# Attention-expert mixture: gates before the products, or behind them, by token tile

### What is the reference?

```python
rw = _gating(hidden_states, sim_matrix, gates)      # softmax over the active of 16 experts
q = jnp.einsum('bte,bted->btd', rw, jnp.einsum('btc,ecd->bted', hidden_states, q_proj))
k = jnp.einsum('bte,bted->btd', rw, jnp.einsum('btc,ecd->bted', hidden_states, k_proj))
v = jnp.einsum('bte,bted->btd', rw, jnp.einsum('btc,ecd->bted', hidden_states, v_proj))
...
attn = jnp.einsum('bqk,bkd->bqd', jax.nn.softmax(scores, axis=-1), v)
mixed = attn[:, :, None, :] * rw[..., None]
return jnp.einsum('bted,edc->btc', mixed, o_proj)
```

### Which lines change?

Tokens now lie on partitions in the products. For each of 8 token tiles (128 tokens) and each pair of experts, TensorE multiplies the ungated states by the weights of both experts (q, k, v: 384 columns, three matmuls of high and low parts). The gate of a token is then a scalar per partition: of the even pairs ScalarE scales each expert's 192 columns into a ring and GpSimd adds them up; of the odd pairs VectorE scales and adds in one instruction. GpSimd joins the two sums. The output side does the same: ungated attended values times the output weights (now split in high and low, 64 rows for each of two experts), gated behind the product, in 16 rounds. The gate transposes and broadcasts are gone. The weights that are split grow from 49 x 64 to 64 x 64 columns, in 6 parts for 5. The key blocks of attention 4 and the cast of the integers move on GpSimd from the mixture into attention 2; the residual of the last batch of attention 2 moves into the mixture; one load of expert weights (moe2a) moves to the end of attention 4's scores.

Cut to its core:

```diff
+            # TensorE
+            def gated3(n):
+                t, k = divmod(n, PAIRS3)
+                if k == 0 and t % 2 == 0:
+                    pe.wait_ge(sig["hT"], 3 * B + t // 2 + 1)
+                    pe.wait_ge(sig["h3_lo"], t // 2 + 1)
+                if n >= 4:
+                    pe.wait_ge(sig["z_dve"], n - 3) if n % 2 else pe.wait_ge(sig["z_act"], n - 2)
+                a, c = slice(t * P, (t + 1) * P), slice(k * 6 * D1, (k + 1) * 6 * D1)
+                o = bank(ZBANK3 + n % 4)[:, 0:6 * D1]
+                mm(o, hThi3[:, a], W3hi[:, c], start=True, stop=False)
+                mm(o, hThi3[:, a], W3lo[:, c], start=False, stop=False)
+                mm(o, hTlo3[:, a], W3hi[:, c], start=False, stop=True).then_inc(sig["z_even" if n % 2 == 0 else "z_odd"], 1)
...
+            def outputs3(r):
...
+                for i, (a, o) in enumerate(((aThi, O3hi), (aThi, O3lo), (aTlo, O3hi))):
+                    m0 = mm(bank(k), a[lo, t // 2, q], o[lo, c], start=(i == 0), stop=(i == 2))
+                    m1 = mm(bank(k + 1), a[up, t // 2, q], o[up, c], start=(i == 0), stop=(i == 2))
...
             def mixture3():
-                    if i < UNITS3:
-                        mm(bank(4 + i % 2), rows32[:, e:e + 1].broadcast_to([P, P]), gT3[:, p * HALF:(p + 1) * HALF],
-                           start=True, stop=True).then_inc(sig["bc_mm"], 1)
-                        for o, a in ((bank(2 + p), e * 3 * D1), (bank(6 + p), e * 3 * D1 + 2 * D1)):
-                            a = slice(a, a + P)
-                            mm(o, qkv3hi[:, a], Hhi[v % 3], start=(e == 0), stop=False)
-                            mm(o, qkv3hi[:, a], Hlo[v % 3], start=False, stop=False)
-                            m = mm(o, qkv3lo[:, a], Hhi[v % 3], start=False, stop=(e == E1 - 1))
+                for n in range(SLOTS3 + ROUNDS3):
+                    r = n - SLOTS3
+                    if n < SLOTS3:
+                        gated3(n)
+                    else:
+                        outputs3(r)
...
+            # ScalarE, for the even n, q = 0 and 1
+                    A(Z3[:, v % RING3, :], PS[:, ZBANK3 + n % 4, q * 3 * D1:(q + 1) * 3 * D1], ACT.Identity,
+                      scale=G16[:, t, e:e + 1]).then_inc(sig["z_act"], 1)
...
+            # VectorE, for the odd n, q = 0 and 1
+                    if v % PAIRS3 == 0:
+                        dve.wait_ge(sig["z_act"], v + 1)
+                        if t >= 2:
+                            dve.wait_ge(sig["v3_set"], t - 1)
+                    else:
+                        dve.wait_ge(sig["z_dve"], v)
+                    stt(o, PS[:, ZBANK3 + n % 4, q * 3 * D1:(q + 1) * 3 * D1], G16[:, t, e:e + 1],
+                        Z3[:, v % RING3, :] if v % PAIRS3 == 0 else o, ALU.mult, ALU.add).then_inc(sig["z_dve"], 1)
...
             # VectorE, before
-                    tt(XE[:, i % 2, :], PS[:, 4 + i % 2, :], hT[:, p * HALF:(p + 1) * HALF], ALU.mult)\
-                        .then_inc(sig["xe_set"], 1)
-                    tt(heads(mixT[:, i % 4, :], T), heads(PS[:, 4 + i % 2, :], T), ab, ALU.mult)\
-                        .then_inc(sig["mix_set"], 1)
...
             # GpSimd
-                tt(Hlo[i % 3], XE[:, i % 2, :], Hhi[i % 3].bitcast(F32), ALU.subtract).then_inc(sig["xe_lo"], 1)
+                    a = Z3[:, (n - 1) % RING3, :] if k == 2 else sumP3
+                    tt(sumP3, a, Z3[:, n % RING3, :], ALU.add).then_inc(sig["z_sum"], 1)
...
+            for t in range(NT):
+                sums3(t)
+            for t in range(NT):
+                outs3(t)
...
+                    a = Y3[:, (n - 1) % RING3, :] if k == 2 else outP3
+                    tt(outP3, a, Y3[:, n % RING3, :], ALU.add).then_inc(sig["y_sum"], 1)
...
             # GpSimd, in attention 2
             for k in range(len(W3)):
                 pool.wait_ge(sig["w3_hi"], k + 1)
+                tt(W3lo[:, part3(k)], w2place[:, part3(k)], W3hi[:, part3(k)].bitcast(F32), ALU.subtract)\
                     .then_inc(sig["w3_lo"], 1)
+                if k < B:
+                    key_block4(k)
+            cast_ints()
```

More of the change, by code:

```diff
@@ L332, in turn_bank, with turns3 @@
             return {0: 6, 0.5: 4, 1: 6}.get(s, 0) + b % 2
[L334 to L341, removed]
+        def turns3(n, what):
+            found = []
+            for b in range(B):
+                at = (TURNS3 if b < B - 1 else LAST3)[what]
+                found += [b if len(at) == 1 else 2 * b + j for j in range(len(at)) if n == 2 * b * PAIRS3 + at[j]]
+            return found
         def part3(k):
-            n = (E1 * 3 + 1) * D1
+            n = E1 * 4 * D1
             return slice(k * n // len(W3), (k + 1) * n // len(W3))
@@ L396, in rsqrt, with key_block4 @@
                     tt(rstd[:, t], vareps[:, t], half_neg[:, 0:2], ALU.pow).then_inc(sig["ln_rstd"], 1)
[L398 to L403, removed]
+            def key_block4(b):
+                a = kT[:, 1, b * KEYS:(b + 1) * KEYS].unsqueeze(1).broadcast_to([P, H, KEYS])
+                tt(heads(kblk[4][:, b, :], KEYS), a, hm.unsqueeze(2).broadcast_to([P, H, KEYS]), ALU.mult)\
+                    .then_inc(sig["kblk4_set"], 1)
@@ new lines, in low_states3, with sums3 @@
+            def low_states3(b):
+                pool.wait_ge(sig["hT"], 3 * B + b + 1)
+                a = slice(b * T, (b + 1) * T)
+                tt(hTlo3[:, a], hT[:, a], hThi3[:, a].bitcast(F32), ALU.subtract).then_inc(sig["h3_lo"], 1)
+            def sums3(t):
+                for k in range(2, PAIRS3):
+                    n = t * PAIRS3 + k
+                    pool.wait_ge(sig["z_act"], n + 1)
+                    if k > 2:
+                        pool.wait_ge(sig["z_sum"], t * (PAIRS3 - 2) + k - 2)
+                    elif t:
+                        pool.wait_ge(sig["v3_set"], t)
+                    a = Z3[:, (n - 1) % RING3, :] if k == 2 else sumP3
+                    tt(sumP3, a, Z3[:, n % RING3, :], ALU.add).then_inc(sig["z_sum"], 1)
+                pool.wait_ge(sig["z_sum"], (t + 1) * (PAIRS3 - 2))
+                pool.wait_ge(sig["z_dve"], (t + 1) * PAIRS3)
+                if t >= 2:
+                    pool.wait_ge(sig["qkT_mm"], t - 1)
+                d = sumD3[:, t % 2, :]
+                tt(qk3[:, t % 2, :], sumP3[:, 0:2 * D1], d[:, 0:2 * D1], ALU.add).then_inc(sig["qk_sum"], 1)
+                v = [x[:, 2 * D1:].unsqueeze(1).broadcast_to([P, 2, D1]) for x in (sumP3, d)]
+                tt(v3d[:, t // 2, t % 2, :].rearrange("p (k d) -> p k d", k=2), v[0], v[1], ALU.add)\
+                    .then_inc(sig["v3_set"], 1)
@@ new lines, in outs3 @@
+            def outs3(t):
+                b, j = divmod(t, 2)
+                for k in range(2, PAIRS3):
+                    n = t * PAIRS3 + k
+                    pool.wait_ge(sig["y_act"], n + 1)
+                    if k > 2:
+                        pool.wait_ge(sig["y_sum"], t * (PAIRS3 - 2) + k - 2)
+                    elif t:
+                        pool.wait_ge(sig["mix_set"], t)
+                    a = Y3[:, (n - 1) % RING3, :] if k == 2 else outP3
+                    tt(outP3, a, Y3[:, n % RING3, :], ALU.add).then_inc(sig["y_sum"], 1)
+                pool.wait_ge(sig["y_sum"], (t + 1) * (PAIRS3 - 2))
+                pool.wait_ge(sig["y_dve"], (t + 1) * PAIRS3)
+                if j == 0 and b >= 2:
+                    pool.wait_ge(sig["resid"], 3 * B + b - 1)
+                tt(out3[:, b % 2, j * C:(j + 1) * C], outP3, outD3[:, t % 2, :], ALU.add).then_inc(sig["mix_set"], 1)
@@ L925, in attend3 @@
                 for k in range(j + 1):
-                    m = mm(bank(k2)[:, cols][:, j * P:(j + 1) * P], v3d[:, b, k, :],
-                           PT3[:, t % 2, k * P:(k + 1) * P], start=(k == 0), stop=(k == j))
+                    m = mm(bank(ABANK3)[:, a:a + P], v3d[:, b, k, :], PT3[:, t % 2, k * P:(k + 1) * P],
+                           start=(k == 0), stop=(k == j))
                 m.then_inc(sig["a3_mm"], 1)
[L930 to L939, removed]
@@ L941, in mixture3 @@
-            def mixture3():
[L942 to L950, removed]
-                pe.wait_ge(sig["w3_lo"], len(W3))
[L952 to L955, removed]
+            def outputs3(r):
+                t, half = divmod(r, 2)
+                pe.wait_ge(sig["a3_lo"], t // 2 + 1)
+                if r >= 2:
+                    pe.wait_ge(sig["y_dve"], 4 * (r - 1))
+                    pe.wait_ge(sig["y_act"], 4 * (r - 1))
+                else:
+                    pe.wait_ge(sig["z_dve"], SLOTS3)
+                    pe.wait_ge(sig["z_act"], SLOTS3)
+                c, q = slice(half * HALF, (half + 1) * HALF), slice(t % 2 * P, (t % 2 + 1) * P)
+                k = ZBANK3 + r % 2 * 2
+                lo, up = slice(0, D1), slice(D1, 2 * D1)
+                for i, (a, o) in enumerate(((aThi, O3hi), (aThi, O3lo), (aTlo, O3hi))):
+                    m0 = mm(bank(k), a[lo, t // 2, q], o[lo, c], start=(i == 0), stop=(i == 2))
```

(165 more changed lines are left out.)

270 lines of the change are left out of this document (92 added, 178 removed).

### What did one profiled run look like?

How to read it: one execution, slowest core, us unless ns; L and a number is a source line. 1 busy time by engine, 2 the same in 40 slices (tenths; PEclk the granted TensorE clock), 3 DMA queues, 4 the chain that set the end, 5 groups by cost and what they waited for, 6 DMA issues and landing times.

```text
span 522.7 us, 7124 instructions
## 1 busy us (share of the span) xinstructions
PE 437.0 (84%) x2386; PEld 330.0 (63%) x2386; DVE 338.5 (65%) x870; ACT 248.8 (48%) x528; POOL 235.9 (45%) x206
## 2 busy tenths in 40 slices
PE   4777998889899889628798986978887999888897
PEld 3656886568688445416586665944454598646696
DVE  5687464858894478674853849777755600699943
ACT  1575766556576468402234332025553377144441
POOL 1345987967778433214575565044420000234520
PEclk9797999999999989866999999889997899899889
DMA  8500000000000470000000000030000000000001
GB/s 350 236 1 0 2 1 2 0 0 2 0 2 0 165 321 1 1 0 2 1 1 1 0 1 0 2 112 0 1 3 0 0 1 2 0 2 0 1 1 40
DMA packets 2195, 16.39 MB, mean 31 GB/s; under 512 B 368, under 2 KB 1008, under 8 KB 1264
## 3 DMA queue, kind: packets, MB, share of 16 engines
q1 hardware_dynamic: 2160, 15.94, 7.7%
HBM read 15.42 MB, written 0.52 MB: 30 GB/s over the span
## 4 chain that ended last, share of the span: by engine, by line
PE 41%; POOL 22%; DVE 21%; issue 11%; ACT 3%; DMA 1%; POOLq 0%; DVEq 0%; ACTq 0%
POOL rounded_scores L448 8%; PE banks L828 5%; POOL pair L448 4%; POOL rounded_probsT L448 4%; PE banks L835 2%; PE banks L976 2%; PE banks L977 2%; PE banks L978 2%; DVE smax L1891 2%; DVE ln_h L1605 2%; PE banks L1034 2%; PE banks L1085 2%; PE banks L1093 2%; DVE ln_stats L1589 2%; POOL ln_rstd L396 1%
## 5 line engine op out<-in xcount | busy, mean ns | idle before, releaser
L396 POOL TENSOR_TENSOR ln_rstd<-ln_var_eps,half_neg 128x2 f32<-128x2 f32 x32 | 22.5, 703 | 138.3 <-DVE ln_var_eps L1594 138.2
L1823 DVE TENSOR_TENSOR scores<-region,banks 128x512 f32<-128x512 f32 x64 | 43.7, 684 | 40.8 <-ACT region L1446 18.3
L1446 ACT ACTIVATE region<-banks 128x512 f32<-128x512 f32 x68 | 40.7, 599 | 34.5 <-PE banks L739 31.4
L1361 ACT ACTIVATE scores<-scores 128x512 f32<-128x512 f32 x48 | 30.3, 630 | 55.2 <-DVE scores L1892 34.0
L448 POOL TENSOR_TENSOR rounded_scores<-scores,rounded_probsT 128x512 fp32r<-128x512 f32 x32 | 42.3, 1324 | 11.1 <-ACT rounded_probsT L1453 11.0
L835 PEld LDWEIGHTS banks<-in_first,scores 128*128 128x128 f32 x192 | 25.1, 150 | 32.6 <-issue 15.2
L1623 DVE SCALAR_TENSOR_TENSOR in_first<-banks,tanh_gain,in_first 128x256 f32<-128x256 f32 x32 | 15.2, 475 | 39.7 <-PE banks L1116 29.2
L1496 ACT CAST rounded_probsT<-scores 128x512 fp32r<-128x512 f32 x32 | 19.8, 620 | 40.0 <-PE banks L978 22.0
L835 PE MATMUL banks<-in_first,scores 128*128 128x128 f32 x192 | 31.5, 290 | 8.4 <-ACT scores L1361 5.4
L1453 ACT CAST rounded_probsT<-scores 128x512 fp32r<-128x512 f32 x48 | 29.5, 615 | 9.7 <-DVE scores L1823 9.7
L482 POOL TENSOR_TENSOR rounded_scores<-scores,rounded_probsT 128x512 fp32r<-128x512 f32 x21 | 26.9, 1285 | 15.1 <-ACT rounded_probsT L1496 13.2
(11 more groups left out here) (312 smaller groups left out, 1219.6 us busy)
## 6 DMA issues: line engine op xcount, KB each, us to landing
in_moe0a<-p_moe0a SPq DMA_DIRECT2D x1, 2176.0 KB, 12.1
in_moe0b<-p_moe0b SPq DMA_DIRECT2D x1, 2176.0 KB, 16.8
w_high<-p_mixw SPq DMA_DIRECT2D x1, 2080.0 KB, 7.9
in_moe0a<-p_moe2a SPq DMA_DIRECT2D x1, 2048.0 KB, 12.4
in_moe0b<-p_moe2b SPq DMA_DIRECT2D x1, 2048.0 KB, 17.8
w_high<-p_gqa SPq DMA_DIRECT2D x1, 1408.0 KB, 5.8
in_first<-p_first SPq DMA_DIRECT2D x1, 1228.0 KB, 5.5
in_attn<-p_attn SPq DMA_DIRECT2D x1, 993.0 KB, 7.5
```

Source lines behind the costliest of these rows:

```text
L1361: A(S[:, i % 6, :], S[:, i % 6, :], ACT.Exp, scale=1.0 if s == 4 else SCALE[s])\
L1446: A(H1[:, i % 2, :], PS[:, 6 + i % 2, :], ACT.Gelu_apprx_tanh).then_inc(sig["h1"], 1)
L1823: tt(Hg[:, i % 2, :], H1[:, i % 2, :], PS[:, 4 + i % 2, :], ALU.mult).then_inc(sig["hg"], 1)
```

### What were the times without the change?

| what | before |
|---|---|
| time, median of 3 runs | 525.89 us (523.25 to 526.28) |
| the profiled execution's own time | 524.62 us |
| its span | 522.7 us |
| PE (TensorE matmul) busy | 437.0 us, 84% |
| DVE (VectorE) busy | 338.5 us, 65% |
| ACT (ScalarE) busy | 248.8 us, 48% |
| POOL (GpSimd) busy | 235.9 us, 45% |
| chain that ended last, by engine | PE 41%, POOL 22%, DVE 21%, issue 11% |

### What was predicted before the run?

VectorE was taken to bound the mixture: some 88 us of work, gates perhaps 2 us earlier, ending near 321 us never idle, 331 with a tenth idle, against 340.9. That 10 us gain gave 516 us, range 505 to 528.

### What happened to the run time?

Faster: a run takes 3.6% less time than it did.

| what | before | after |
|---|---|---|
| time, median | 526.09 us (4 runs, 523.25 to 526.32) | 506.42 us (4 runs, 504.16 to 508.03) |
| ratio, 95% interval | | 0.9635 [0.9581, 0.9689] |
| span of the profiled execution | 522.7 us | 505.7 us |
| gates of the first half complete | 235.60 us | 226.98 us |
| end of the products (last matmul before, start of the last gated sum after) | 307.2 us | 280.5 us |

A forecast was written before the change was run, and what follows sets the result against it.

The forecast's parts named there:

- the sign: Whole kernel: faster by over 1% at 0.63, within 1% at 0.23, slower by over 1% at 0.14.
- TensorE sets the pace of the products before: Long first part of the mixture before: TensorE full, 46 matmuls in 10 us; the change cuts 49 us to about 32.
- VectorE sets the pace after: Mixture after the change: VectorE, not TensorE, sets the pace, with a net 12 us more work.
- The count of VectorE's work, 88 us: Mixture, first half's gates to attention 4's scores: VectorE has some 88 us of work.
- The gated sums: VectorE in the mixture: 64 sums of 192 columns at 0.40 us and 64 of 128 at 0.30, 26 + 19 = 45 us.
- The softmax: Attention's softmax on VectorE in the mixture: five microseconds a batch, its subtraction alone 1.05 us a tile.
- the second half's gates, the norms and the waits between the sums: Rest of VectorE's forecast work in the mixture: counted within the 88 us, 23 us left for it.
- Idle time: VectorE in the mixture: a tenth idle, moving its end from near 321 us to near 331.
- The earlier gates: First half's gates: perhaps 2 us earlier, because attention 2's last residual and norm move behind them.
- the key blocks and casts bring nothing: GpSimd in attention 2: key blocks and integer casts fill its idle time; nothing counted for them.
- The end of the stage: End of the mixture, at attention 4's scores: near 331 us, against 340.9 before.
- 10 us were forecast: Whole kernel: 10 us gained, from the mixture ending near 331 us against 340.9 before.

### Why the prediction had the sign and half of the size

The main cause: with the gates behind the products, a unit of products no longer needs a broadcast matmul, a multiplication, a rounding and a subtraction ahead of it, and its matmuls have 384 columns for 512. The product part of the stage shrank from 71.6 us to 53.5 us. That 18.1 us is the largest gain; how much of it the missing relay and how much the fewer columns give was not taken apart. The output part gave back 7.9 us (33.7 to 41.6), so the stage is 10.2 us shorter. The gates are also complete 8.6 us earlier, and 1.8 us were lost behind attention 4's start. With the last residual and norms of attention 2 put back in front of the gates in the kernel after, 15.3 of the 18.8 us at attention 4's start remained, counted from the residual of attention 2's first batch.

- That TensorE sets the pace of the products before was right, but not the whole of it. With a third of the products left out of the kernel before, 14 us of matmuls, the kernel took 519.45 us, 6.6 us less, and the products were 3.9 us shorter. In a stretch at the full clock GpSimd's splits were then the fullest engine's work (8.27 of 10 us), and over the products the granted clock fell from 0.94 to 0.84. The change took away a quarter of the columns, the broadcasts and the relay of every unit.
- That VectorE sets the pace after was right in part. With half of the columns of its gated sums left out, VectorE worked 9.7 us less and the stage was 4.2 us shorter; the kernel took 501.19 us. TensorE stands beside it in the products, 86% busy against 85%.
- The count of VectorE's work, 88 us, was too high: it was busy 75.6 us from the first gated sum to attention 4. The gated sums were forecast as 45 us and took 48.9 (26.5 + 22.4). The softmax was forecast with a subtraction of 1.05 us a tile, the figure before. It took 0.35 us, because it had been waiting for GpSimd (below); the whole softmax of the four batches took 14 us for the 20 forecast. For the second half's gates, the norms and the waits between the sums 23 us were left, and VectorE was busy 12.7 us with all that is not sum or softmax: the waits had been counted as work.
- Idle time was mis-sized the other way. The forecast allowed VectorE a tenth, 9.4 us; it was idle 18.3 of 93.9 us, a fifth. On the output side alone it was idle 10.6 of 41.6 us.
- The earlier gates were forecast at 2 us and came 8.6 us earlier. This is the term that was mis-sized with no other against it. The reason given, the last residual and norm moved behind them, holds for 5.4 us: with them put back in the kernel after, the gates came that much later, counted from the residual of attention 2's first batch (up to there the traced executions differ by up to 3.1 us), and attention 4 began 3.6 us later. The other 3.2 us come with either order, as attention 2 ends earlier; why stays open. The early gates are worth little by themselves: with the same work moved in the kernel before alone they came 5.2 us earlier by the same count, attention 4 began 1.9 us earlier, and the time was 0.9984 of before [0.9961, 1.0006].
- That the key blocks and casts bring nothing, as they fill idle time of GpSimd, is not shown. Moved alone into the kernel before they cost 0.55%, because the norm behind them on GpSimd had to wait for the last cast, and the gates came 6.8 us later by the same count. But the part of the stage behind the products became 3.6 us shorter. In the kernel after the norm does not wait, so this relief may be a part of the 19.7 us.
- The end of the stage was forecast at 331 us and came at 322.1, 8.9 us earlier. Of these, 6.6 us are the gates. Less work (12.4 us) against more idle time (8.9 us, and 1.2 us between the gates and the first gated sum) leaves only 2.3 us: that the stage itself came out at 95.1 us, near the 97.4 of the forecast, is in part luck. So 10 us were forecast and 19.7 measured (17.0 between the two traced executions).

### What carries over to other kernels?

Where a per-token factor multiplies into a sum over experts, ask on which side of the matmul it is one scalar per partition: there it costs one pass over the result and no broadcast, and the matmuls start before the factor is known. Count what each unit needs ahead of its first matmul on every engine; a relay over four engines per unit can stand close behind a full TensorE, as here GpSimd's 8.27 of 10 us with a third of the products gone. Before moving work into an engine's idle time, look what stands behind it in that engine's order.

### What did the runs show of the hardware?

VectorE's subtraction from buffer to buffer waits for GpSimd's running instruction. The timeline of the kernel before:

```profile
296.13 1.30 POOL L482 TENSOR_TENSOR rounded_scores<-scores,rounded_probsT 128x512 fp32r<-128x512 f32 x1
296.15 1.43 DVE L1987 TENSOR_SCALAR region<-region 128x256 f32<-128x256 f32 x1
...
316.15 3.13 POOL L411 TENSOR_SCALAR in_ints<-in_ints 128x1152 f32<-128x1152 f32 x1
...
317.89 1.47 DVE L1987 TENSOR_SCALAR region<-region 128x128 f32<-128x128 f32 x1
```

Both subtractions end 0.1 to 0.2 us behind the end of the GpSimd instruction beside them (297.58 against 297.43, 319.36 against 319.28), whatever their size. In the kernel after, beside adds of 0.46 to 0.61 us on GpSimd, the same subtraction takes 0.29 to 0.36 us. VectorE's reduction of the same data, at 295.69 us beside a GpSimd split, took 0.42 us, as it does in the kernel after. With the key blocks and casts moved out of the end of the stage in the kernel before, the subtractions there went back to their short times, 0.29 and 0.35 us for 0.95, 1.77 and 1.47 us:

```profile
318.58 0.29 DVE L1989 TENSOR_SCALAR region<-region 128x128 f32<-128x128 f32 x1
320.88 0.35 DVE L1989 TENSOR_SCALAR region<-region 128x256 f32<-128x256 f32 x1
323.38 0.29 DVE L1989 TENSOR_SCALAR region<-region 128x128 f32<-128x128 f32 x1
```

Those among the units, where GpSimd's splits stayed, still took up to 1.44 us. The Trainium skill, in Advanced Engine Details and Errata, section VectorE Performance Modes, says that "GPSIMD instructions and 2p Vector instructions will interfere/block eachother" at a shared port; the trace agrees, with 1.43 against 0.35 us.

The granted clock took back what fewer matmuls would have given: with a third left out of the kernel after, the output side ran at 0.54 for 0.72, hence mostly at the lower level of 1.2 GHz, and TensorE was busy 27.6 us for 28.0. In the kernel after, the pairs below ran at the lower clock from 299.9 to 308.6 us, behind a wait of TensorE of 2.5 us for the softmax that ended at 298.3 us; from 300 to 310 us the granted clock was 0.54.

Two matmuls of 64 rows on the two halves of the array run side by side. The timeline of the kernel after, at the full clock and at the lower one:

```profile
281.28 0.39 PE L1042 MATMUL banks<-rounded_w_high,rounded_probsT 64*128 64x512 f32 x1
281.32 0.39 PE L1043 MATMUL banks<-rounded_w_high,rounded_probsT 64*128 64x512 f32 x1
281.51 0.40 PE L1042 MATMUL banks<-rounded_w_high,rounded_probsT 64*128 64x512 f32 x1
...
305.19 0.62 PE L1042 MATMUL banks<-rounded_w_high,rounded_probsT 64*128 64x512 f32 x1
305.19 0.62 PE L1043 MATMUL banks<-rounded_w_high,rounded_probsT 64*128 64x512 f32 x1
305.62 0.62 PE L1042 MATMUL banks<-rounded_w_high,rounded_probsT 64*128 64x512 f32 x1
```

A pair starts every 0.23 us, the time of one matmul of 512 columns, or every 0.43 us at the lower clock. The Trainium skill, in TensorEngine Tiling (Array Packing), section Key Properties, says that tiles of the array work independently and in parallel; the trace agrees with these 0.23 us a pair.
